# The product with the reciprocal roots moved to GpSimd in a reordered step of a token mixer, and an output copy put behind the first gathers

## The chip, the cores and the metric

One core of a Trainium2 chip runs the whole program. The metric is the device time of one execution in microseconds, from runs on the chip; the profile is of one execution.

## The reference

The model is a block of three parts on 8192 tokens of 256 channels (8 sequences of 1024): half a mixture of experts, a token mixer of the kind RWKV-6, and half the same mixture of experts again, each behind a layer norm and each added to its input.

- Mixture: the router picks 2 of 16 experts per token. An expert takes at most 1280 rows, in order of arrival; the rest is dropped. An expert is a layer of 256 to 1024 with exact GELU and one of 1024 to 256; the results are weighted by the gates and added up.
- Mixer: from the normed row x and the row before it, xx = x(t-1) - x(t), five mixtures are made, x + xx * (maa + m), with m from a small tanh network. They give r, k, v, a gate g and a decay w = exp(-exp(...)) per channel. Per head of 64 channels a state S is updated by S = w * S + k v, and y = r (S + u k v). Then y is normed per head, scaled by ln_g and ln_b, multiplied by g, and multiplied by Wo.

## The kernel before

The program is a row of stages: constants, `route` (norm, router and scatter of rows into slots of the experts, for the first mixture), `experts` "a", `mix_and_route` (the mixer, and the router of the second mixture), `experts` "b". In a stage each engine has its own list of instructions, in an order written out by hand, and the engines wait for one another by semaphores. SP is SyncE's queue of DMAs; the indirect DMAs are issued by GpSimd (POOL).

**The mix stage** works on 16 groups of 512 tokens. In step s five groups are in work: X = s + 2 is loaded and normed, F = s + 1 is mixed and projected, L = s goes through the levels, K = s - 1 gets its outputs, R = s - 2 is routed; and Z = s - 3 gets its slots and is scattered. Inside a group the recurrence is solved in chunks of 128 tokens by seven levels of halving: `level(L, n)` on PE is 64 small products (32 in level 7); on DVE `take` (called by `keep`) copies a part of them under a mask, and `factors` multiplies r and k by decays of the level, two products of 128x512. Level n + 1 on PE waits for the masked copy of level n and the factors of level n - 1; the factors of level n wait for level n + 1, since they are made in place. Between the levels PE's list holds the other groups' work: `narrow`, `project`, `values`, `rate_and_gate` (the second layers of the decay and gate networks, of F and of L, in two halves), `turn_in`, `turn_keys` and `turn_route` (transposes), `updates`, `inside` and `across` (state updates and outputs of K), `variances`, `output` (the product with Wo). Results go through four PSUM banks, m_B, in a fixed order; whoever reads a bank sets it free.

The path of K's outputs: ACT copies them to `Y` and squares them to `Y2` (`outputs`); PE means the squares (`variances`); ACT makes the reciprocal root by Ln and Exp in `Y2` (`deviations`); `normal` multiplies `Y` by it; ACT applies ln_g and ln_b (`affine`); `gated` multiplies by the gate into `yg`; PE multiplies by Wo (`output`); `add_out` adds the residual. GpSimd's list holds `totals` (products of decays), `mix_add` (a sum of 128x512 for each of ten mixtures; DVE's `mix_in` makes the summand in a ring of three), the roots of both norms, and the scatters. ACT's `decays` makes the decays out of what DVE's `clamp` left, and `arrived` copies the turned rows of X.

**The last expert.** In `experts` the rows of each expert go through in blocks of 512, 512 and 256 rows, in units of 256. PE's `up` and `down` products run in chunks of 128 hidden channels; ACT does GELU, DVE splits the result into a high and a low part (`split_h`) for exactness, and reads out finished units (`out`). Finished units are added to rows of `acc` in memory by indirect DMAs. For the last expert of the second mixture this is done otherwise: when all earlier additions have landed, GpSimd fetches the rows of `acc` (`fetch`) into `sums`, DVE adds them to the result (`merge`, in line with the splits), and GpSimd writes the sums to the output (`write`). All rows that the last expert doesn't touch come from a copy of `acc` to the output, eight DMAs of 1 MB each that SP issues as soon as the earlier additions have landed; the first `write` waits until the copy has landed (`copied`).

Of the kernel before, what the change touches and what calls it, by code (L numbers as in the profile page):

```python
# [7 lines left out]
ALU = mybir.AluOpType  # L8
# [469 lines left out]
def experts(nc, S, tag):  # L478

    with ExitStack() as ctx:  # L480
# [99 lines left out]
        with nc.Block() as block:  # L580
            @block.sync
            def _(sp):
                def weights(i, u, k):
                    if due(part(i, u, k)):
                        sp.wait_ge(w_split[k % 2], part(i, u, k))
                    e = i * 2 + u
                    src = w1_d[e][:, k, :] if k < 2 else w2_d[e][:, (k - 2) * 4:(k - 1) * 4, :]
                    sp.dma_start(staged(k), src).then_inc(w_loaded[k % 2], 16)

                def load(i, u, b, ks=range(DC)):  # L590
                    m = units(b)[-1]
                    if due(i * NU + (u - 1) * UNITS + m + 1):
                        sp.wait_ge(xp_free, i * NU + ((u - 1) * UNITS + m + 1))
                    e = i * 2 + u
                    n0, n1 = b * FULL // BLK, (b * FULL + SIZES[b]) // BLK
                    for j in range(QUADS):
                        for k in ks:
                            cs = slice(k * P + j * BLK, k * P + j * BLK + BLK)
                            sp.dma_start(xq[b][j * BLK:(j + 1) * BLK, k, :].rearrange("i (n d) -> i n d", d=BLK),  # L599
                                         x_d[e][:, n0:n1, cs]).then_inc(xq_loaded[b], 16)  # L600

                def load_tails(i, u):
                    if due(i * NU + (u - 1) * UNITS):
                        sp.wait_ge(xp_free, i * NU + (u - 1) * UNITS)
                    sp.dma_start(tails[u][:, :, :], tail_d[i * 2 + u][:, :, D:ROW]).then_inc(tails_loaded[u], 16)

                def bias(i, u):
                    if due(i * NU + (u - 1) * UNITS):
                        sp.wait_ge(out_ready, i * NU + (u - 1) * UNITS)
                    sp.dma_start(b2[u][:, :], S.b2[i * 2 + u].partition_broadcast(P)).then_inc(b2_loaded[u], 16)  # L610

                for k in range(2):
                    weights(0, 0, k)
                load(0, 0, 0, (0,))
                load_tails(0, 0)
                for k in range(2, 4):
                    weights(0, 0, k)
                load(0, 0, 1)
                bias(0, 0)
                load(0, 0, 2)  # L620

                def step(i, first, last):
                    for u in range(2):
                        if not (last and u == 1):
                            i1, u1 = (i, 1) if u == 0 else (i + 1, 0)
                            for k in range(2):
                                weights(i1, u1, k)
                            load(i1, u1, 0)
                            load_tails(i1, u1)
                            bias(i1, u1)  # L630
                            for k in range(2, 4):
                                weights(i1, u1, k)
                            load(i1, u1, 1)
                            load(i1, u1, 2)

                loop_with_ends(sp, E // 2, step)
                if tag == "a":
                    sp.wait_ge(S.kept, 16 * (KEEPS + 2))
                if END:
                    for m in range(UNITS):  # L640
                        sp.wait_ge(stored[m], (E - 1) * 32)
                    n = T // PARTS
                    for j in range(PARTS):
                        sp.dma_start(S.out[j * n:(j + 1) * n, :], S.acc[tag][j * n:(j + 1) * n, :]).then_inc(copied, 16)
                    sp.wait_ge(copied, PARTS * 16)
# [289 lines left out]
def mix_and_route(nc, S):  # L935

    with ExitStack() as ctx:
# [189 lines left out]
        with nc.Block() as block:  # L1127
# [20 lines left out]
            def _(dve):  # L1148
# [94 lines left out]
                def state(g):  # L1243
                    filled(dve, "U", g)
                    hold(dve, tot_done, g * 7 + 7)
                    filled(dve, "Y1", g - 1)
                    u = bank("U", g)[:, :].rearrange("p (q r n) -> p q r n", r=2, n=N)
                    for q in range(chunks(g)):
                        hold(dve, state_done, states(g) + 2 * q)
                        at = g % 2 * GQ + q  # L1250
                        for r in range(2):
                            dve.scalar_tensor_tensor(
                                out=St[:, at + 1, r, :], in0=St[:, at, r, :],
                                scalar=whole[g % 2][:, r * GQ + q:r * GQ + q + 1], in1=u[:, q, r, :],
                                op0=ALU.mult, op1=ALU.add).then_inc(state_done, 1)
                    dve.wait_ge(state_done, states(g) + 2 * chunks(g))
                    dve.sem_inc(free[fills["U", g][0]], 1)

                def normal(g):
                    dve.wait_ge(dev_ready, g + 1)  # L1260
                    dve.tensor_tensor(Y[:, :, :], Y[:, :, :], Y2[:, :, :], ALU.mult).then_inc(yr_ready, 1)

                def gated(g):
                    dve.wait_ge(affine_ready, g * 2 + 2)
                    filled(dve, "O1", g - 1)
# [65 lines left out]
                    drains(dve.tensor_tensor(pex[:, :, :].rearrange("p (q k) e -> p q k e", k=TOPK), ohk,  # L1331
                                             pC.unsqueeze(2).to_broadcast([P, GQ, TOPK, E]), ALU.mult), "C", g)

                def assign(g):
                    u, w = g % 2, g % RING
                    drained(dve, "C", g)
                    c(dve.tensor_reduce(pos[:, :, :].rearrange("p q k -> p (q k)"), pex[:, :, :], AX.X, ALU.add))
# [11 lines left out]
                    c(dve.reciprocal(gt[:, :, 0], den[:, :]))  # L1349
                    c(dve.tensor_copy(row[w][:, :, TOKEN].bitcast(U32), S.token[:, tiles(g)]))  # L1350
                    c.settle()
                    c(dve.tensor_tensor(gt[:, :, 1], gt[:, :, 0], ex[u][:, :], ALU.mult))
                    c(dve.tensor_copy(row[w][:, :, FIRST], ef[u][:, :, 0]))
                    c.settle()
# [31 lines left out]
                for s in STEPS:  # L1386
# [17 lines left out]
                        clamp(F, 0)  # L1404
                    if live(K):
                        state(K)
                    factors(L, 2)
                    keep(L, 3)
                    if live(F):
                        clamp(F, 1)  # L1410
                    if live(Z):
                        assign(Z)
                    factors(L, 3)
                    keep(L, 4)
                    if live(F):
# [7 lines left out]
                    factors(L, 4)  # L1423
                    keep(L, 5)
                    if live(K) and not live(L):
                        normal(K)
                    if live(R):
                        choose(R)
                    if live(K) and live(L):
                        normal(K)  # L1430
                    factors(L, 5)
                    keep(L, 6)
                    factors(L, 6)
                    if live(R) and live(L):
                        places(R)
                    if live(K):
                        gated(K)
                    if live(X):
                        for m in range(2):
                            mix_in(X, m)  # L1440
# [11 lines left out]
            def _(pool):  # L1452
                def totals(g):
                    pool.wait_ge(w_ready, g + 1)
                    for l in range(LEVELS):
                        if l:
                            pool.wait_ge(tot_done, g * 7 + l)
                        if l + 1 < LEVELS:
                            hold(pool, rp_done, (g - 1) * 7 + l + 2)
                            hold(pool, ks_done, (g - 1) * 7 + l + 2)  # L1460
                        else:
                            hold(pool, state_done, states(g - 1))
                        to = part_of[l + 1] if l + 1 < LEVELS else whole[g % 2]
                        pool.tensor_tensor(to[:, :], pieces(l)[:, :, 0], pieces(l)[:, :, 1],
                                           ALU.mult).then_inc(tot_done, 1)

                def mix_add(g, m):
                    f, k = mix_of(m)
# [42 lines left out]
                for s in STEPS:  # L1511
# [19 lines left out]
                            mix_add(F, m)  # L1531
                    if live(Z):
                        scatter(Z, (1,))
                    if live(L):
                        pool.wait_ge(prod_ready, L * 8 + 7)
                    if live(Z):
# [13 lines left out]
            def _(act):  # L1550
# [132 lines left out]
                for s in STEPS:  # L1683
# [15 lines left out]
                        normalise(X)  # L1699
                    if live(L):  # L1700
                        gates(L, 1)
                    if live(X):
                        arrived(X)
                    if live(F):
                        decays(F)
                    if live(K):
                        outputs(K)
                    if live(R) and not live(L):
# [25 lines left out]
            def _(pe):  # L1734
# [234 lines left out]
                for s in STEPS:  # L1969
# [15 lines left out]
                    idle_last(L, 3)  # L1985
                    if live(F):
                        mixes_of(F, range(6, 8))
                    rate_and_gate(F, L, 0)
                    if live(L):
                        level(L, 2)  # L1990
                    if live(R) and live(L):
                        turn_route(R)
                    if live(F):
# [2 lines left out]
                    if live(L):  # L1996
                        level(L, 3)
                    rate_and_gate(F, L, 1)
                    if live(X):
                        turn_in(X)  # L2000
                    if live(K):
                        inside(K)
                    if live(F):
                        mixes_of_rest(F, 0)
                    if live(L):
# [227 lines left out]
```

## Time and profile before

| | us |
|---|---|
| three runs | 3022.47, 3028.73, 3029.22 |
| median | 3028.73 |
| the profiled execution | 3023.81 |
| its span, first to last instruction | 3022.1 |
| mix stage | about 1175 to 2070 |
| experts of the second mixture | from 2074 on |

Over the span PE is busy 90%, DVE 64%, ACT 55%, GpSimd 36%; the mean granted clock of TensorE is 0.974. How to read the rows below: times are in microseconds from the start of the span. In a timeline a row is a run of like instructions: its start, its length, engine, line, operation, what it writes and reads, how many; in square brackets the idle time of the engine in front of it and what ended that. The tiles have their prefix: m_ in the mix stage, be_ in the second experts' stage. L1763 are the levels on PE, L1922 the products of `rate_and_gate`, L1228 and L1239 the two products of `factors`, L1215 `take`, L1185 `mix_in`, L1261 `normal`, L1266 `gated`, L1471 `mix_add`, L1788 the transposes, L1942 `output`, L780 `fetch`.

### The profile page before, as it was taken

The numbers are of one execution on the slowest core, as the hardware profiler recorded it, in microseconds if no ns is written. First come the engines' busy times: TensorE is split into PE (matmuls) and PEld (weight loads), VectorE is DVE, ScalarE is ACT, GpSimd is POOL, SyncE is SP. The second block draws the span as 40 slices with busy tenths as digits, with TensorE's granted clock in tenths as the row PEclk, the third lists the DMA queues.
The fourth block names the chain that finished last, engine by engine and source line by source line (L and its number), as shares of the span: only waits on it lengthen the run. The fifth ranks groups of instructions, "written<-read, shape, count | busy, mean of one in ns | idle before, by whom it ended". The sixth has DMA issues, their size and how long they took to land. (4 is left out here: it accounts for less than half of the span.)

```text
span 3022.1 us, 63559 instructions
## 1 busy us (share of the span) xinstructions
PE 2723.2 (90%) x21994; PEld 2170.5 (72%) x21994; DVE 1927.3 (64%) x4588; ACT 1649.1 (55%) x2813; POOL 1090.7 (36%) x1011
## 2 busy tenths in 40 slices
PE   6636999999999995899999999984999999999997
PEld 6625888888888883465656565653888888888886
DVE  5644666666666653578878888754666666666664
ACT  5514656656656652355555565542656656656663
POOL 2671322322322323334555556432232232232233
PEclk9999999999999997999999999996999999999998
DMA  9935544545544526301111111015445445445444
GB/s 338 316 117 119 89 82 90 89 81 89 89 80 89 90 37 186 143 16 44 34 54 37 52 37 51 33 44 116 81 86 95 79 87 94 81 85 94 82 67 150
DMA packets 541567, 281.23 MB, mean 93 GB/s; under 512 B 398487, under 2 KB 503707, under 8 KB 541056
## 3 DMA queue, kind: packets, MB, share of 16 engines
q1 hardware_dynamic: 479200, 202.41, 26.9%
q0 software_dynamic: 57888, 75.16, 14.5%
q8 instruction: 128, 2.10, 0.3%
q10 hardware_dynamic: 4224, 0.52, 0.1%
q14 instruction: 127, 1.04, 0.1%
HBM read 150.57 MB, written 146.41 MB: 98 GB/s over the span
## 5 line engine op out<-in xcount | busy, mean ns | idle before, releaser
L769 POOL DMA_INDIRECT acc_a<-ae_ob,ae_to x160 | 259.5, 1622 | 676.5 <-ACT ae_ob L718 568.9
L769 POOL DMA_INDIRECT acc_b<-be_ob,be_to x150 | 243.7, 1625 | 639.7 <-ACT be_ob L718 589.8
L736 ACT ACTIVATE be_h<-be_pH,b 128x512 f32<-128x512 f32 (+1 forms) x384 | 236.7, 616 | 363.9 <-PE be_pH L663 327.2
L736 ACT ACTIVATE ae_h<-ae_pH,b 128x512 f32<-128x512 f32 (+1 forms) x384 | 236.5, 616 | 346.4 <-PE ae_pH L663 327.8
L1471 POOL TENSOR_TENSOR m_xf<-m_tmp,m_xT 128x512 f32<-128x512 f32 x160 | 179.7, 1149 | 195.6 <-DVE m_tmp L1185 91.2
L1500 POOL DMA_INDIRECT slots_b<-m_row,m_sidx x128 | 135.6, 1060 | 213.4 <-issue 157.2
L1763 PEld LDWEIGHTS m_PP<-m_RP,m_KS 64*64 64x64 f32 x6656 | 120.4, 140 | 71.4 <-issue 70.6
L470 POOL DMA_INDIRECT slots_a<-ar_row,ar_sidx x128 | 125.9, 984 | 99.6 <-issue 73.2
L663 PE MATMUL ae_pH<-ae_xT0h,ae_w_0h 128*128 128x512 f32 (+1 forms) x256 | 88.3, 345 | 72.5 <-DVE ae_xT0l L845 71.4
L1763 PE MATMUL m_PP<-m_RP,m_KS 64*64 64x64 f32 x6656 | 135.5, 227 | 14.3 <-DVE m_A L1215 14.3
L1185 DVE SCALAR_TENSOR_TENSOR m_tmp<-m_B,m_ch,m_xx 128x512 f32<-128x512 f32 x160 | 113.9, 740 | 37.6 <-PE m_B L1873 27.6
L1228 DVE TENSOR_TENSOR m_RP<-m_RP,m_tot 128x512 f32<-128x512 f32 x96 | 76.9, 801 | 76.9 <-PE m_PP L1763 74.9
L690 PE MATMUL be_pO<-be_w,be_hT3h 128*128 128x512 f32 x320 | 118.4, 400 | 4.5 <-DVE be_hT3l L862 4.3
L690 PE MATMUL be_pO<-be_w,be_hT0h 128*128 128x512 f32 x320 | 118.7, 401 | 1.5 <-DVE be_hT0l L862 1.4
L690 PE MATMUL ae_pO<-ae_w,ae_hT0h 128*128 128x512 f32 x320 | 118.5, 401 | 1.3 <-DVE ae_hT0l L862 1.2
L663 PE MATMUL be_pH<-be_xT0h,be_w_0h 128*128 128x512 f32 (+1 forms) x256 | 88.4, 345 | 34.5 <-DVE be_xT0l L845 31.0
L690 PE MATMUL be_pO<-be_w,be_hT1h 128*128 128x512 f32 x320 | 117.3, 397 | 2.0 <-DVE be_hT1l L862 2.0
L690 PE MATMUL be_pO<-be_w,be_hT2h 128*128 128x512 f32 x320 | 118.1, 399 | 0.0
L690 PE MATMUL ae_pO<-ae_w,ae_hT3h 128*128 128x512 f32 x320 | 117.2, 397 | 0.1
L690 PE MATMUL ae_pO<-ae_w,ae_hT1h 128*128 128x512 f32 x320 | 117.1, 397 | 0.0
L690 PE MATMUL ae_pO<-ae_w,ae_hT2h 128*128 128x512 f32 x320 | 117.0, 396 | 0.0
L862 DVE TENSOR_TENSOR ae_hT0l<-ae_h,ae_hT0h 128x512 fp32r<-128x512 f32 (+1 forms) x96 | 57.9, 603 | 91.2 <-ACT ae_hT0h L736 91.2
(346 smaller groups left out, 8722.4 us busy)
## 6 DMA issues: line engine op xcount, KB each, us to landing
ae_stage<-in_w SPq DMA_DIRECT2D x64, 512.0 KB, 3.6
be_stage<-in_w SPq DMA_DIRECT2D x64, 512.0 KB, 3.5
slots_a<-empty SPq DMA_DIRECT2D x5, 4160.0 KB, 25.0
slots_b<-empty SPq DMA_DIRECT2D x5, 4160.0 KB, 31.3
ae_xq<-slots_a SPq DMA_DIRECT2D x252, 64.0 KB, 2.7
be_xq<-slots_b SPq DMA_DIRECT2D x252, 64.0 KB, 2.6
ar_xin<-in_x SPq DMA_DIRECT2D x16, 512.0 KB, 10.2
m_xin<-acc_a SPq DMA_DIRECT2D x16, 512.0 KB, 5.0
```

What stands on the lines that cost most here:

```text
L470: pool.indirect_dma_start(S.slots[tag][:, :], bass.IndirectOffsetOnAxis(ap=sidx[u][:, q, k:k + 1], axis=0), row[u][:, q, :], None, bounds_ ...
L663: t = pe.matmul(pH[c % 2][:, 0:SIZES[b]], w1[u][a][:, k, f * P:(f + 1) * P], xT[(u * BLOCKS + b) % 2][z][:, k, 0:SIZES[b]], start=(n == 0) ...
L690: pe.matmul(to[:, q % 2, :], hT[s][HI][:, ts], w2[u][:, f, :, :].rearrange("p s d -> p (s d)"), start=(f == 0), stop=(f == FC - 1), skip_g ...
L736: t = act.activation(dst[:, 0:SIZES[b]], pH[c % 2][:, 0:SIZES[b]], ACT.Gelu, bias=S.b1[:, bass.ds(i * (2 * FC) + (u * FC + f), 1)])
L769: pool.indirect_dma_start(S.acc[tag][:, :], bass.IndirectOffsetOnAxis(ap=to[m][:, q:q + 1], axis=0), ob[m][:, q, :], None, bounds_check=T ...
L862: dve.tensor_tensor(hT[s][LO][:, 0:SIZES[b]], h32[c % 2][:, 0:SIZES[b]], hT[s][HI][:, 0:SIZES[b]], ALU.subtract).then_inc(h_split, 1)
L1185: drains(dve.scalar_tensor_tensor(out=tmp[m % TMP][:, :], in0=bank(f"M{m}", g)[:, :], scalar=ch[:, 1 + f, k:k + 1], in1=xx[g % 2][:, k, :] ...
L1228: dve.tensor_tensor(rp[:, :, 1, :], rp[:, :, 1, :], pieces(l)[:, :, 0:1].to_broadcast([P, DC * GT >> (l + 1), 1 << l]), ALU.mult).then_inc ...
L1471: pool.tensor_tensor(xf[f][:, k, :], tmp[m % TMP][:, :], xT[g % 2][:, k, 1:GT + 1], ALU.add).then_inc(mixed, 1)
L1500: pool.indirect_dma_start(S.slots["b"][:, :], bass.IndirectOffsetOnAxis(ap=sidx[w][:, q, k:k + 1], axis=0), row[w][:, q, :], None, bounds_ ...
L1763: t = pe.matmul(PP[c * N:c * N + N, h, to], ks[rows, r, ts], rp[rows, r, ss], start=True, stop=True, skip_group_check=True)
```

## The change

1. SP waits for the fetched rows of units 0 and 1 of the last expert before it issues the copy of `acc` to the output.
2. `normal` goes from DVE to GpSimd, between the second and third part of the scatter of Z. `gated` moves forward in DVE's list, from behind the factors of level 6 and `places` to a place ahead of them; in the last steps (no L) it stands ahead of `choose`.
3. `assign` is cut into `slots_of` (places and slot numbers) and `shares_of` (the gates); the first part moves ahead of the factors of level 2.
4. On PE the first half of `rate_and_gate` goes behind level 2, and `turn_in` behind `inside`. On ACT `decays` goes ahead of `arrived`.

```diff
@@ experts, block.sync @@
                     for m in range(UNITS):
                         sp.wait_ge(stored[m], (E - 1) * 32)
+                    for m in units(0):
+                        sp.wait_ge(fetched[m], 32)
                     n = T // PARTS
@@ mix_and_route, block.vector @@
-                def normal(g):
-                    dve.wait_ge(dev_ready, g + 1)
-                    dve.tensor_tensor(Y[:, :, :], Y[:, :, :], Y2[:, :, :], ALU.mult).then_inc(yr_ready, 1)
-
...
-                def assign(g):
+                def slots_of(g):
...
                     c(dve.tensor_copy(row[w][:, :, TOKEN].bitcast(U32), S.token[:, tiles(g)]))
                     c.settle()
+
+                def shares_of(g):
+                    u, w = g % 2, g % RING
                     c(dve.tensor_tensor(gt[:, :, 1], gt[:, :, 0], ex[u][:, :], ALU.mult))
...
                     if live(K):
                         state(K)
+                    if live(Z):
+                        slots_of(Z)
                     factors(L, 2)
                     keep(L, 3)
                     if live(F):
                         clamp(F, 1)
                     if live(Z):
-                        assign(Z)
+                        shares_of(Z)
                     factors(L, 3)
...
                     if live(K) and not live(L):
-                        normal(K)
+                        gated(K)
                     if live(R):
                         choose(R)
-                    if live(K) and live(L):
-                        normal(K)
                     factors(L, 5)
                     keep(L, 6)
+                    if live(K) and live(L):
+                        gated(K)
                     factors(L, 6)
                     if live(R) and live(L):
                         places(R)
-                    if live(K):
-                        gated(K)
@@ mix_and_route, block.gpsimd @@
+                def normal(g):
+                    pool.wait_ge(dev_ready, g + 1)
+                    pool.tensor_tensor(Y[:, :, :], Y[:, :, :], Y2[:, :, :], ALU.mult).then_inc(yr_ready, 1)
...
                     if live(Z):
                         scatter(Z, (1,))
+                    if live(K):
+                        normal(K)
                     if live(L):
                         pool.wait_ge(prod_ready, L * 8 + 7)
@@ mix_and_route, block.scalar @@
+                    if live(F):
+                        decays(F)
                     if live(X):
                         arrived(X)
-                    if live(F):
-                        decays(F)
@@ mix_and_route, block.tensor @@
-                    rate_and_gate(F, L, 0)
                     if live(L):
                         level(L, 2)
+                    rate_and_gate(F, L, 0)
...
                     rate_and_gate(F, L, 1)
+                    if live(K):
+                        inside(K)
                     if live(X):
                         turn_in(X)
-                    if live(K):
-                        inside(K)
```

## Rows read from the trace of the kernel before

**Rows 1.** PE by stretch: its length, PE's busy time, granted clock, DMA share, GB/s

```profile
1526.11:1576.56 50.45, 47.16 (x727) 0.97 0.13 44
1535.80:1539.20 3.40, 3.40 (x72) 0.50 0.02 5
1576.56:1625.41 48.85, 45.84 (x735) 1.00 0.15 46
1724.67:1773.63 48.96, 45.66 (x727) 1.00 0.14 45
```

**Rows 2.** PE's waits from 1290 to 1960: us in total, times, longest

```profile
PE m_B L1922 <- DVE m_tmp L1185: 16.2, 13, 1.4
...
PE m_B L1942 <- DVE m_yg L1266: 8.7, 13, 0.7
PE m_B L1922 <- DVEq L1257: 3.8, 6, 0.7
PE m_PT L1788 <- ACT m_KR L1565: 3.8, 8, 0.6
```

**Rows 3.** Timeline of PE, parts of two mix steps

```profile
1564.38 1.16 PE L1763 MATMUL m_PP<-m_RP,m_KS 64*64 64x64 f32 x64
...
1567.77 1.15 PE L1763 MATMUL m_PP<-m_RP,m_KS 64*64 64x64 f32 x32
...
1586.02 1.14 PE L1922 MATMUL m_B<-m_twg,m_dgw 64*128 64x256 f32 x8 [1.12 <-DVE m_tmp L1185]
...
1594.50 1.14 PE L1922 MATMUL m_B<-m_twg,m_dgw 64*128 64x256 f32 x8 [0.71 <-DVEq L1257]
```

**Rows 4.** Timeline of DVE, the same steps

```profile
1557.27 1.14 DVE L1228 TENSOR_TENSOR m_RP<-m_RP,m_tot 128x512 f32<-128x512 f32 x1
1558.33 1.57 DVE L1239 TENSOR_TENSOR m_KS<-m_KS,m_tot 128x512 f32<-128x512 f32 x1
...
1564.31 1.23 DVE L1261 TENSOR_TENSOR m_Y<-m_Y 128x1024 f32<-128x1024 f32 x1
1565.61 0.69 DVE L1228 TENSOR_TENSOR m_RP<-m_RP,m_tot 128x512 f32<-128x512 f32 x1
...
1584.04 1.32 DVE L1215 COPY_PREDICATED m_A<-m_lev,m_PP 128x512 f32<-128x512 int32 x1
...
1586.45 0.75 DVE L1185 SCALAR_TENSOR_TENSOR m_tmp<-m_B,m_ch,m_xx 128x512 f32<-128x512 f32 x1 [0.58 <-POOL m_xf L1471]
```

**Rows 5.** Timeline of POOL, the same steps

```profile
1556.78 2.58 POOL L1471 TENSOR_TENSOR m_xf<-m_tmp,m_xT 128x512 f32<-128x512 f32 x2 [3.68 <-DVE m_wl L1177]
...
1572.34 2.13 POOL L1471 TENSOR_TENSOR m_xf<-m_tmp,m_xT 128x512 f32<-128x512 f32 x2 [3.33 <-DVE m_tmp L1185]
```

**Rows 6.** Timeline of ACT, the Exp of the reciprocal root

```profile
1561.82 1.06 ACT L1602 ACTIVATE m_Y<-m_Y 128x1024 f32<-128x1024 f32 x1
```

**Rows 7.** Timeline of PE in the last expert

```profile
2974.16 0.50 PE L690 MATMUL be_pO<-be_w,be_hT1h 128*128 128x512 f32 x1 [1.96 <-DVE be_hT1l L862]
...
2984.33 0.80 PE L690 MATMUL be_pO<-be_w,be_hT3h 128*128 128x512 f32 x1 [4.33 <-DVE be_hT3l L862]
```

**Rows 8.** PE by stretch, columns as in rows 1, behind its long hole

```profile
2983.00:2990.00 7.00, 5.67 (x16) 0.51 0.27 94
```

**Rows 9.** Timeline of SP's queue: the issues of the copy

```profile
2955.77 5.15 SPq L644 DMA_DIRECT2D out<-acc_b  x8
```

**Rows 10.** SP's waits: the wait for the copy at the end

```profile
SPq L580 <- DMA out<-acc_b: 24.4, 1, 24.4
```

**Rows 11.** The line of the gathers: ns min/median/max, first and last start, landing

```profile
L780 POOL DMA_INDIRECT be_sums<-acc_b,be_to x10: 1007/1012/1240, 2956.7 to 2988.8; - x10
...
DMA to landing us min/median/max: 2.9/19.8/22.7
```

**Rows 12.** Timeline of POOL: the last unit's write

```profile
3012.56 0.97 POOL L791 DMA_INDIRECT out<-be_ob,be_to  x1 [5.93 <-DVE be_ob L887]
```

**Rows 13.** PE's waits from 1960 to 2078, columns as in rows 2

```profile
PE m_B L1942 <- DVE m_yg L1266: 9.3, 3, 4.9
```

## The prediction

> **What bounds the kernel now.** I read the views in this order: the busy time and granted clock by stretch, who waited for whom on PE, then one step of the mix stage on PE, DVE, POOL and ACT in order of time, and last the end of the program. The change touches two places only: the mix stage (16 groups of tokens, one started per step) and the last expert.
>
> In the mix stage PE is the bound, with holes. A step takes 48.85 us, of which PE is busy 45.84; every second one is of the other parity (three state updates instead of four) and takes 48.96 at full clock, but 50.45 where the granted clock falls to 0.50 for 3.4 us [rows 1]. There are six such falls in the 13 steady steps, each right behind the longest hole, of nearly 1.4 us. Over 14 steps the holes that the change aims at are 16.2 us (gate product waits for DVE to empty its bank), 8.7 (output product waits for yg), 3.8 (second gate product waits for the state) and 3.8 (turn waits for the normalised rows): 32.5 us [rows 2]. That is 0.67 a time ahead of the output; ahead of the first and the second gate product one step shows 1.12 and 0.71 [rows 3].
>
> At the end DVE executes merge(0) and merge(1) in line with the splits that PE needs. They wait for gathered rows of `sums`, so PE stands 1.96 us and then 4.33 us [rows 7], after which the clock is at 0.51 for 7 us [rows 8]. The gathers are slow because the 8 MB copy to the output runs at that time: it is issued at 2955.8 and ends 24.4 us after its last issue, at 2985.3 [rows 9, 10]; gathers land after 19.8 us in the median, 2.9 at best [rows 11].
>
> **End: the copy behind the first gathers.** SP now waits for the four gathers of units 0 and 1. The first is issued at 2956.7, the others behind it at some 1.3 us each (1.01 of one and 0.3 of idle), so the fourth at 2960.8; without the copy beside it I give it the best landing, 2.9 us, so 2963.7. Both merges, which stand on DVE behind the sums of their units' outputs, then find their rows. PE gets back 1.96 + 4.33 = 6.3 us, and the clock stays up: 5.67 us of work at 0.51 would take 2.9, so 2.8 more. Together 9.1. Nothing is queued behind SP's wait but the copies. They start 8 us later and end at about 2993 if they take the same 29.5 us. The writes of the first four units, eight at 1.3 us, then end at about 3003.5; the last unit's write moves from 3012.56 [rows 12] to 3003.5. The two meet, so the cover is just used up: each us by which the copy takes longer costs a us. Bounds: 9.1, and 5 if the copy ends 4 us later than I have it. The gathers of units 2 and 3 now run under the copy; with the worst landing of 22.7 us they come by about 2989, about when merge(2) is due now less the 9 us. **I take 9.0.**
>
> **Mix: level 2 ahead of the gate product, inside ahead of turn.** On PE the first gate product (`rate_and_gate(F, L, 0)`) waited 1.12 us for DVE's mix_in. Level 2 now stands in front. It needs the masked copy of level 1 on DVE, which begins at 1584.04 and takes 1.32 [rows 4]; with some 0.1 of hand-over PE goes on at about 1585.35, against 1584.90 when it became free: 0.45 of hole instead of 1.12. Then the gate product's bank is free and it costs no wait. But the 0.67 won is not kept: the second gate product ends its wait on the state update, whose time DVE sets. Its hole grows from 0.71 to 1.38. So this reorder alone gives nothing in such a step unless DVE is earlier too. In the steps of the other parity the state is done about half a us sooner, and the turn's hole (eight times, 3.8 in all [rows 2]) goes, because inside, which needs nothing late, stands ahead of it: **0.2 for such a step**. `slots_of` (some 1 us of small operations) and the move of `decays` ahead of `arrived` lie in waits of DVE and ACT for PE, DVE's for levels 3 and 4; I cost them at nothing, and at up to 0.2 per step if the cover is gone, because the rest of the mixes needs the bank that clamp(F, 1) empties.
>
> **Mix: the product on GpSimd, gated earlier.** DVE loses 1.23 us per step [rows 4] and GpSimd gains one product of 128x1024. A sum of 128x512 there takes 1.07 (two in 2.13 [rows 5]); twice that is 2.15. It starts when ACT's Exp ends, 1562.9 [rows 6], and GpSimd is idle then. What does it hold up? Two products of two SBUF tiles on DVE, 0.69 each when alone, took 1.14 and 1.57 while GpSimd did two sums, which themselves took 2.58 instead of 2.13 [rows 4, 5]: the times fit only if each waited for the other's whole instruction. The last third of choose(R) (counts and running sums, all of two SBUF tiles) falls under the product. The trace shows no such small operation beside a GpSimd product. Bounds: nothing, or the whole 2.15. The nearest row is that of the large products, so I take the small ones as held too: from about 1563.2 to 1565.2; about 1 us of choose remains, so it ends at 1566.3 and level 5's factors start there instead of 1565.6. The masked copy follows, level 7 begins at about 1568.3 instead of 1567.77: **0.53 lost**. The old product was no burden to PE there: the factors also waited for level 6, which ended at 1565.5 [rows 3]. `gated` then runs at 1568.2 to 1569.4, under level 7, and is done before PE asks: the hole of 0.67 is gone. Net **0.15 per step**; were the small operations not held, 0.67, some 7 us more in 14 steps.
>
> The Trainium skill ("SBUF — State Buffer", section on the two separate sides) says that the port pair shared by VectorE and GpSimd is an exclusive lock for a whole instruction, and counts a VectorE operation with two SBUF inputs among those that take it. By that rule small operations are held like large ones, so it gives the 0.15 and not the 0.67; the two stretched products agree with it, and no run here yet shows the small ones.
>
> DVE also starts the next mix_in about 0.55 earlier (no gated in front of it), so GpSimd starts its sums, totals and roots that much earlier, and PE's step 0.15: a lead of **0.4**. It shortens DVE's 0.58 wait for GpSimd ahead of mix_in [rows 4], hence the state, hence the second gate hole (1.38 to about 1.0). So a step of the one parity gains 0.15 + 0.4 = 0.55, one of the other 0.75; 13 steady steps: **8.5**.
>
> **The clock.** The fall followed holes of nearly 1.4 us in six steady steps and never one of 1.12 or less. The largest hole forecast is 1.0, so I let the falls go: 50.45 − 48.96 = 1.49 each, **8.9**. Bounds 0 and 8.9.
>
> **First and last steps.** The two first steps have larger holes still at the gate product; I take **1** from them, bounds 0 and 3. In the drain the output waits 9.3 us for yg in three steps [rows 13]. There gated comes earlier, in two of them ahead of choose, but GpSimd's product is 0.9 us longer on the path. I take a third, **3.4**; bounds 0 and 7.
>
> **Sum.** 9.0 + 8.5 + 8.9 + 1 + 3.4 = 30.8. The profiled execution took 3023.8 (span 3022.1), so 2993. Of the three runs shown two lie 5 us above it, at 3029; I don't know why, and lay the forecast between, at **2996**, own range 2989 to 3002.
>
> **Rivals.**
> - *The holes only move and the falls of the clock stay* (or sit in another step). For it: the second gate hole could be 1.38 without the lead. Against: the lead. It leaves 21.9 of gain: 3002 to 3007.
> - *The small operations aren't held*: 7 more, 2987 to 2991. For it: no row shows them held.
> - *The copy sets the end*: 4 less at the end and so 2997 to 3003; for it, the cover is just used up.
> - *Slower: the product gets in front of DVE's factors of level 5.* If it begins late, at 1565.4 instead of 1563, both factors wait for its whole 2.15, level 7 starts about 2.1 late, and the output about 1.4 later than now. 14 steps: 20 us; a hole of 2.1 is beyond those that a fall followed: 14 x 1.49 = 21 more. Less 12.4 (end and drain) and 5 (lead): about 3048. It decides from about 0.8 us of delay, where the hole at level 7 (0.53 and the delay) comes near 1.4. Against: ACT's Exp ends 2.6 us before level 6 does, and nothing moved makes it later.
> - *The edits do nothing*: the gathers are as late without the copy, and all holes come back elsewhere: 3024 to 3029.
>
> **Chances.** Forecast 0.50; falls stay 0.25; small operations not held 0.08; copy sets the end 0.08; nothing 0.05; slower 0.04. The range takes in all but the last two: 2985 to 3010. About 0.3% (9 us) can be told from no change: faster 0.91, same 0.05, slower 0.04.
>
> **What would show it.** In the changed trace: gathers of units 0 and 1 landing in about 3 us and merges without a wait; PE without a fall of the clock in the last expert; a hole of some 0.45 ahead of level 2, about 1.0 ahead of the second gate product, none ahead of the output, about 0.5 ahead of level 7; DVE's running sums stretched by the product; steps of about 48.2 us at a granted clock of 1.00. A step that stays above 48.8, or falls of the clock as often as before, makes the forecast wrong by 9 us; a copy that ends behind 2995 makes the end wrong.

## The result, and the profile after

The changed kernel takes 2999.5 us (median of four runs, 2993.6 to 3002.0) against 3025.7 for the kernel before (four runs, 3022.5 to 3029.2): ratio 0.991, 95% interval 0.9888 to 0.9932. It is faster, and it lies in the range forecast around 2996. Its profiled execution took 2993.6 us; its span is 2991.9 against 3022.1, so 30.2 us are to be found in the two traces.

First the mix stage by stretch. Before: the 13 steady steps and the drain behind them (columns as in [rows 1]).

```profile
1277.95:1921.73 643.78, 601.63 (x9453) 0.98 0.12 40
1921.73:2074.26 152.53, 110.97 (x1571) 0.86 0.13 45
```

The same two stretches after, and then the first four steady steps, and the seventh and eighth:

```profile
1274.67:1905.95 631.28, 594.48 (x9453) 1.00 0.13 41
1905.95:2053.38 147.43, 109.24 (x1571) 0.88 0.14 47
...
1274.67:1322.19 47.52, 43.73 (x705) 1.00 0.01 2
1322.19:1369.59 47.40, 45.53 (x726) 1.00 0.08 24
1369.59:1417.37 47.78, 45.83 (x734) 1.00 0.13 42
1417.37:1465.76 48.39, 45.62 (x726) 1.00 0.15 46
...
1563.83:1612.90 49.07, 46.10 (x735) 1.00 0.14 46
1612.90:1661.55 48.65, 45.87 (x727) 1.00 0.14 45
```

All six falls of the clock are gone: each of the 13 steps has 1.00, the seven not shown too. But from the fifth step on they alternate: two neighbours take 49.07 + 48.65 = 97.7 us, and before, at full clock, 48.85 + 48.96 = 97.8 [rows 1]. They average 48.9, which by the prediction's own sign (steps that stay above 48.8) makes the forecast wrong there. The rows show a gain at full clock only in the first steps. In us, by where it came from, beside the terms of the forecast:

| part of the span | forecast | measured |
|---|---|---|
| up to the level 0 that begins the first steady step | 1.0 | 3.3 (1277.95 to 1274.67) |
| 13 steady steps, falls of the clock | 8.9 | 8.9 (all six gone, at the forecast's 1.49 each) |
| 13 steady steps, the rest | 8.5 | 3.6 (12.5 − 8.9) |
| drain | 3.4 | 5.1 (152.53 to 147.43) |
| second experts without the end | 0 | 1.7 |
| end: first gather to last write | 9.0 | 7.6 (57.12 to 49.55) |
| sum | 30.8 | 30.2 |

So the sum came out by terms that missed in opposite directions, which is luck. The 3.3 of the first row hold a fall of the clock, 6.8 us long at 1218.4 in the trace before, which the trace after does not have. The kernel with the end alone (below), whose mix stage is that of before, does not have it either: that gain is not the change's.

PE's waits in the mix stage after, 1290 to 1960 (columns as in [rows 2]):

```profile
PE m_PP L1770 <- DVE m_A L1217: 26.5, 41, 1.6
PE m_B L1929 <- DVEq L1259: 10.6, 11, 1.2
```

The holes ahead of the output product, the first gate product and the turn [rows 2] have left the list; levels 2 and 7 (line 1770) and the second gate product (line 1929, waiting for the state on DVE) stand in their place. One step on PE, with level 2 at 1572.77, the second gate product at 1582.08, level 7 at 1604.87 and the output product at 1607.99:

```profile
1572.77 1.16 PE L1770 MATMUL m_PP<-m_RP,m_KS 64*64 64x64 f32 x64 [0.60 <-DVE m_A L1217]
...
1582.08 1.14 PE L1929 MATMUL m_B<-m_twg,m_dgw 64*128 64x256 f32 x8 [1.22 <-DVEq L1259]
...
1604.87 1.15 PE L1770 MATMUL m_PP<-m_RP,m_KS 64*64 64x64 f32 x32 [0.58 <-DVE m_A L1217]
...
1607.99 1.99 PE L1949 MATMUL m_B<-m_Wo,m_yg 128*128 128x256 f32 x8
```

The same step on DVE and then on POOL. On DVE, line 1309 counts the choices, line 1264 is gated, line 1187 is mix_in; on POOL, line 1470 is the product, 1505 a scatter of slots, 1476 the sums of the next mix.

```profile
1574.03 0.75 DVE L1187 SCALAR_TENSOR_TENSOR m_tmp<-m_B,m_ch,m_xx 128x512 f32<-128x512 f32 x1 [0.89 <-POOL m_xf L1476]
...
1599.66 2.27 DVE L1309 TENSOR_TENSOR m_cnt<-m_oh 128x64 f32<-128x64 f32 x1
...
1604.62 1.21 DVE L1264 TENSOR_TENSOR m_yg<-m_Y,m_G 128x1024 f32<-128x1024 f32 x1
```

```profile
1599.40 2.44 POOL L1470 TENSOR_TENSOR m_Y<-m_Y 128x1024 f32<-128x1024 f32 x1 [0.91 <-ACT m_Y L1609]
...
1608.93 2.13 POOL L1476 TENSOR_TENSOR m_xf<-m_tmp,m_xT 128x512 f32<-128x512 f32 x2 [2.26 <-DVE m_tmp L1187]
1611.22 0.99 POOL L1505 DMA_INDIRECT slots_b<-m_row,m_sidx  x1 [0.15 <-PE m_B L1880]
```

The count, 0.224 us alone, takes 2.27 and ends when the product does (1601.93 and 1601.84): a small operation of DVE is held for the whole product. gated is done long before PE asks for yg. And mix_in waits 0.89 for GpSimd, not less than the 0.58 of [rows 4] but more.

The end, in two fences: the copy's issues on SP's queue, the line of the gathers with its landings, POOL's first gather and its writes of the finished units; then PE's clock in the stretch that holds both early merges (at 2946.24 and 2950.40).

```profile
2941.03 5.62 SPq L646 DMA_DIRECT2D out<-acc_b  x8
...
L782 POOL DMA_INDIRECT be_sums<-acc_b,be_to x10: 1007/1010/1110, 2934.1 to 2956.2; - x10
...
DMA to landing us min/median/max: 2.8/6.0/17.3
...
2934.10 1.11 POOL L782 DMA_INDIRECT be_sums<-acc_b,be_to  x1 [3.20 <-issue]
...
2971.40 1.31 POOL L793 DMA_INDIRECT out<-be_ob,be_to  x1 [14.20 <-issue]
...
2983.65 0.97 POOL L793 DMA_INDIRECT out<-be_ob,be_to  x1 [0.30 <-issue]
```

```profile
2945.00:2952.00 7.00, 7.00 (x36) 1.00 1.00 344
```

The copy begins behind the first gathers, PE has no hole and keeps its clock while the DMA engines are full. The first write goes out 37.3 us after the first gather, and ten of them follow each other at 1.3 us. Before, the last unit's write waited 5.93 us for DVE [rows 12]; now it waits only for its turn. On DVE the last merge begins 44.65 us after the first gather (2978.75):

```profile
2978.75 0.88 DVE L889 SCALAR_TENSOR_TENSOR be_ob<-be_ob,be_gate,be_sums 128x256 f32<-128x256 f32 x2 [0.17 <-DVE be_ob L881]
```

Before, it began at 3010.81, 54.1 behind the first gather at 2956.7 [rows 11]. That path gained 9.4 and the writes 7.6, so about 2 of the gain went to the queue of writes behind the copy.

### The profile page after: what moved, and what is told of

The parts are those of the page before. It is cut to its first block and busy times, and to the rows that moved or that the text cites. A ratio compares the mean times of both kernels' runs of the same rounds, so it can differ in the third digit from the quotient of the medians.

```text
span 2991.9 us, 63573 instructions
## 1 busy us (share of the span) xinstructions
PE 2707.6 (90%) x21994; PEld 2156.7 (72%) x21994; DVE 1936.0 (65%) x4572; ACT 1649.5 (55%) x2813; POOL 1146.2 (38%) x1027
## 5 line engine op out<-in xcount | busy, mean ns | idle before, releaser
L1505 POOL DMA_INDIRECT slots_b<-m_row,m_sidx x128 | 150.9, 1179 | 155.7 <-issue 142.0
L864 DVE TENSOR_TENSOR be_hT0l<-be_h,be_hT0h 128x512 fp32r<-128x512 f32 (+1 forms) x96 | 57.8, 602 | 89.5 <-ACT be_hT0h L738 89.5
```

The costliest lines, as they stand in the source:

```text
L864: dve.tensor_tensor(hT[s][LO][:, 0:SIZES[b]], h32[c % 2][:, 0:SIZES[b]], hT[s][HI][:, 0:SIZES[b]], ALU.subtract).then_inc(h_split, 1)
L1505: pool.indirect_dma_start(S.slots["b"][:, :], bass.IndirectOffsetOnAxis(ap=sidx[w][:, q, k:k + 1], axis=0), row[w][:, q, :], None, bounds_ ...
```

## The experiments

The theory after the result: the end and the falls are worth what the traces show; the steady steps gain nothing at full clock because GpSimd, not DVE, is late for the next mix; and its product costs more there than it frees on DVE. The rivals: the reorders lengthened the second gate hole by themselves; or the gain at the end is what counts and the mix edits cancel each other. Times are medians, and the ratios with their intervals are against the kernel before on the same chip (3023.0, 3022.3 and 3021.9 us in the three sets, 3025.7 in that of the result). Two kernels of different sets are therefore compared by their ratios and by stretches of their traces, not by their medians.

**The end alone**, added to the kernel before:

```
+ for m in units(0):
+     sp.wait_ge(fetched[m], 32)
```

> The kernel before, with nothing but SP's wait for the fetched rows of units 0 and 1. If the end is a matter of the copy alone: PE without a hole or a fall of the clock in the last expert, and about 9.3 us less than before (ratio 0.997), all of it behind the start of the last expert; the mix stage keeps its steps of 48.9 and 50.4. If the gathers of the changed kernel were early for another reason (the mix stage that ends elsewhere): no gain, ratio 1.000.

3014.6 us, 0.9978 (0.9968 to 0.9987). First gather to last write 50.1 us, 7.0 less than before; the steady steps take 643.71, as before, with their six falls. By the trace the end is worth 7 and not 9; the interval of the ratio, 4 to 10 us, can't decide that.

**The product back on DVE**, the rest as changed. GpSimd's call goes; on DVE:

```
  if live(K) and not live(L):
+     normal(K)
      gated(K)
  if live(R):
      choose(R)
+ if live(K) and live(L):
+     normal(K)
```

> The changed kernel with the product back on DVE behind choose; gated stays early. If GpSimd's product only holds up DVE's counting (2.27 us for an operation of 0.22) and gated's early place is what closes the output's hole: the hole of 0.58 ahead of level 7 goes, none comes at the output, and the kernel is 4 to 8 us faster than the changed one (ratio to before about 0.988 to 0.990). If relieving DVE of 1.23 us per step is what pays: steps longer by up to 1.2, some 16 us slower than the changed kernel (ratio about 0.996).

2985.3 us, 0.9885 (0.9868 to 0.9901): some 8 us faster than the changed kernel by the two ratios, 9.0 by the spans of the profiled executions (2982.9 and 2991.9). The steady steps take 7.4 us less than after and the drain, with 142.56 us, 4.9 less; the end takes 1.8 more. PE's row for the steady steps, and PE's and DVE's waits in the later ones (1470 to 1905 and 1466 to 1905):

```profile
1275.80:1899.65 623.85, 594.07 (x9453) 1.00 0.13 41
...
PE m_PP L1771 <- DVE m_A L1217: 11.9, 18, 0.9
PE m_B L1930 <- DVEq L1259: 8.9, 9, 1.2
...
DVE m_tmp L1187 <- POOL m_xf L1479: 10.1, 18, 0.9
```

The same rows of the changed kernel:

```profile
PE m_PP L1770 <- DVE m_A L1217: 17.1, 27, 0.8
PE m_B L1929 <- DVEq L1259: 8.9, 9, 1.2
...
DVE m_tmp L1187 <- POOL m_xf L1476: 10.0, 18, 0.9
```

The holes ahead of one of the levels go (27 to 18 of them): that is level 7, which waited behind the held count. What does not go is the wait of mix_in for GpSimd (10.1 and 10.0) and the second gate hole: the product isn't what makes GpSimd late there.

**The reorders alone**: product and gated at their old places, the copy as before.

```
- gated(K)     # behind factors(L, 5)
+ normal(K)    # on DVE, behind choose(R)
...
+ gated(K)     # behind places(R)
```

> The kernel before with the new order alone (level 2 ahead of the gate product, inside ahead of turn, slots and decays moved); product, gated and the copy as before. If the split of the longest hole ends the falls of the clock: no fall in the steady steps, steps of about 48.9 of either parity, about 9 us less than before (ratio 0.997), with the output's hole of 0.67 still there. If the falls ended because of the output's hole: falls as before, ratio 1.000.

3009.8 us, 0.9966 (0.9953 to 0.9979). The steady steps keep full clock, and the output product waits again (PE's waits from 1322 to 1905, DVE's from 1466 to 1905):

```profile
1275.98:1906.59 630.61, 592.53 (x9453) 1.00 0.13 41
...
PE m_B L1947 <- DVE m_yg L1266: 8.2, 12, 0.7
PE m_B L1927 <- DVEq L1257: 9.6, 10, 1.2
...
DVE m_tmp L1185 <- POOL m_xf L1476: 5.2, 9, 0.6
```

With 630.61 us the reorders by themselves give all of the steady steps' gain (after: 631.28). The second gate hole of 1.2 is theirs too: the first rival holds. The second does not, since this kernel gains without the end. But mix_in's wait for GpSimd is still that of [rows 4], 0.6 in every second step; the 10 us in 18 waits of the two kernels above come with the early gating, wherever the product is made. Against this kernel, gating early without GpSimd's product (the kernel above) gains 6.8 us in 13 steps: 0.5 a step.

**The product on GpSimd alone**: gated at its old place, no reorder, the copy as before.

```
- normal(K)    # DVE, ahead of and behind choose(R)
...
+ normal(K)    # POOL, behind scatter(Z, (1,))
```

> The kernel before with nothing but the product moved to GpSimd; gated at its old place behind the factors of level 6. If GpSimd's product holds up the counting: a hole of 0.5 to 0.6 ahead of level 7, the output's hole of 0.67 stays, each of 14 steps 0.5 longer and the drain 2 longer, so 7 to 10 us slower than before (ratio 1.003). If taking work off DVE pays: level 7 and the output earlier, 10 us faster (ratio 0.997).

3027.8 us, 1.0017 (1.0007 to 1.0026): a loss of some 5 us, less than the 7 to 10 expected. The count is held as in the changed kernel (median 2264 ns over all 16). The holes of 1.35 ahead of the gate product are back in every second step (1322 to 1905), and yet only one fall of the clock begins in the 13 steps, in place of six, which makes up for part of the loss. (The first step also has the end of a fall that began just ahead of it.) mix_in waits 5.2 us in 9 waits for GpSimd here as well (1484 to 1929): GpSimd's product doesn't lengthen that wait.

```profile
1282.27:1929.36 647.09, 599.53 (x9454) 0.99 0.12 40
...
PE m_B L1920 <- DVE m_tmp L1185: 14.8, 12, 1.4
```

One of six holes of 1.35 drew a fall here, and five of six before. So the length of the longest hole alone does not decide whether the clock falls.

**The slower rival**: GpSimd's product behind its wait for level 6.

```
- if live(K): normal(K)
  if live(L): pool.wait_ge(prod_ready, L * 8 + 7)
+ if live(K): normal(K)
```

> The changed kernel with GpSimd's product behind its wait for level 6, so that it begins some 2.5 us later, beside DVE's factors of level 5 instead of the counts. The rival of the prediction that ended slower: factors held for up to 2.15 us, level 7 about 2 late instead of 0.6, the output with a hole of about 1.4; 15 to 20 us slower than the changed kernel without falls of the clock, up to 40 with them. If GpSimd's and DVE's large products shared the port without holding each other: within 5 us of the changed kernel.

3036.7 us, 1.0049 (1.0035 to 1.0063), slower than before; its span, 3029.2, is 37 us longer than that of the changed kernel. POOL, DVE and PE in one step, then PE's steady steps:

```profile
1620.53 2.34 POOL L1470 TENSOR_TENSOR m_Y<-m_Y 128x1024 f32<-128x1024 f32 x1 [3.61 <-PE m_PP L1770]
...
1620.54 2.88 DVE L1230 TENSOR_TENSOR m_RP<-m_RP,m_tot 128x512 f32<-128x512 f32 x1 [1.39 <-PE m_PP L1770]
...
1624.80 1.86 PE L1770 MATMUL m_PP<-m_RP,m_KS 64*64 64x64 f32 x32 [2.09 <-DVE m_A L1217]
...
1277.95:1940.66 662.71, 606.54 (x9453) 0.98 0.12 39
```

DVE's factors begin 0.01 us behind GpSimd's product and are held for all of it (0.69 becomes 2.88). Level 7 waits 2.09, and the steady steps take 31.4 us more than after. The clock fell in seven of the 13 steps.

**Three of the reorders undone** in the changed kernel: inside behind turn, decays behind arrived, slots_of beside shares_of.

```
- if live(K): inside(K)      # PE, ahead of turn_in(X)
...
+ if live(K): inside(K)      # behind it; so decays and slots_of
```

> The changed kernel with inside and turn, decays and arrived, and the slots put back in their old order; level 2 ahead of the gate product, product, gated and the copy as changed. If these three edits are worth 0.2 in every second step and nothing else: the same as the changed kernel within 3 us. If the split of slots or the order of decays costs the bank of the rest mixes: up to 3 us faster. If they matter for the falls of the clock: up to 10 us slower.

3002.0 us, 0.9931 (0.9917 to 0.9945), an interval that overlaps that of the changed kernel; steady steps 633.66 against 631.28. The first of them has a fall of the clock (granted 0.97); the other twelve are at 1.00 and take 584.82 against 583.76, so the three edits are worth about 1 us there. Level 2 ahead of the gate product is thus the one order that this kernel and that of the reorders alone share. That it took the falls away is likely and not shown: it was not run alone, and the product alone, without any reorder, also lost five of the six.

**Late GpSimd, tested directly.** What lies between its two sums in the fence above is the scatter at 1611.22. It is moved ahead of the sums, first in the kernel with the product on DVE, then in the changed one:

```
- scatter(Z, (2,))
+ scatter(Z, (2, 3))         # POOL, ahead of mix_add(X, 0), mix_add(X, 1)
...
- scatter(Z, (3,))           # between the sums
```

> The kernel with the product on DVE and gated early, and with the fourth part of the scatter next to the third, ahead of the sums of the mixtures 0 and 1. If GpSimd's queue (sums, scatter, sums, totals, roots) makes DVE wait 0.9 us for its sum and so sets the hole of up to 1.2 ahead of the second gate product: that wait falls to 0 to 0.3, the hole by as much, and the steps by 0.4 to 0.7: 5 to 8 us faster than without the move. If DVE's own work sets that hole: no change.

> The changed kernel (product on GpSimd) with the fourth part of the scatter next to the third and nothing else. If GpSimd's queue sets the hole ahead of the second gate product here too: DVE's wait of 0.9 for GpSimd's sum goes, steps of about 48.2 instead of 48.9, 6 to 9 us faster than the changed kernel. If the product, which stands in the same queue, delays the scatter so far that the sums come late all the same: within 3 us of the changed kernel.

With the product on DVE: 2977.9 us, 0.9852 (0.9835 to 0.9868), with the shortest mix stage of all the kernels run but one. Its steady steps and the waits of PE in the later ones (1470 to 1905):

```profile
1277.60:1892.64 615.04, 595.22 (x9454) 0.99 0.13 42
...
PE m_PP L1769 <- DVE m_A L1217: 13.4, 19, 0.8
PE m_B L1928 <- DVEq L1259: 0.4, 1, 0.4
```

In the changed kernel: 2991.2 us, 0.990 (0.9883 to 0.9918). DVE's wait for GpSimd falls from 10.0 to 0.3 us, and PE waits for nothing but the levels:

```profile
1280.88:1902.29 621.41, 593.92 (x9453) 1.00 0.13 42
...
PE m_PP L1768 <- DVE m_A L1217: 18.1, 27, 0.8
...
DVE m_tmp L1187 <- POOL m_xf L1476: 0.3, 1, 0.3
```

In both the second gate hole (8.9) is gone with GpSimd's lateness, and the 13 steps lose 8.8 and 9.9 us. That is with a fall of the clock in the first step of each of these two executions, which those that they are compared with do not have; over the other twelve steps it is 11.1 (576.32 to 565.25) and 10.6 (583.76 to 573.15). That is where the gain of the steady steps had gone. The difference between the two, 7.9 us in these twelve steps or 0.7 a step, is again the product's. The total of the second shows less, some 3 us by the ratios (0.990 and 0.991), since its profiled execution lost 6.2 us ahead of the steady steps (they begin at 1280.88), where the clock was low for longer.

**The copy behind unit 0's gathers alone**, with the product on DVE, once without and once with the early scatter:

```
- for m in units(0):
-     sp.wait_ge(fetched[m], 32)
+ sp.wait_ge(fetched[0], 32)
```

> The kernel with the product on DVE and gated early, but SP waits for unit 0's rows alone. There the last unit's result was made 6 us before its write was issued: the copy, about 32 us long, sets the end. If so, the copy starts 2.7 us earlier and the last write comes 2 to 3 us earlier, with unit 1's rows still in time (no hole on PE). If the gathers of unit 1 fall under the copy: a hole of some us at merge(1), and nothing won or a few us lost.

> Product on DVE, gated early, scatter early, and SP's wait for unit 0's rows alone. From the first gather to the last write it was 47.7 us with unit 0 alone and 51.3 with both; if that is kept, 3 us less than with the scatter early and both units (ratio to before 0.984). If the total is set otherwise: the same, 0.985.

2986.3 us, 0.9885 (0.9869 to 0.9901), and 2975.5 us, 0.9853 (0.9835 to 0.987). First gather to last write falls from 51.3 to 47.7 and from 50.9 to 47.8. The copy begins some 3 us earlier, and the end is now some 9.3 us shorter than before (57.12), about what DVE's path alone had gained in the changed kernel; the last unit's write waits for DVE again (rows of the first of the two kernels):

```profile
2976.13 0.97 POOL L792 DMA_INDIRECT out<-be_ob,be_to  x1 [1.03 <-DVE be_ob L888]
```

The totals don't show it (2985.3 and 2986.3; 2977.9 and 2975.5), so this edit is inconclusive by time. The last of these kernels beats both the kernel before, by 46 us, and the changed one, by some 17 by the ratios (0.9853 and 0.991).

## Why the prediction was right, and where it failed

**End, 9.0 forecast, 7.6 measured.** The steps up to the copy came as written: gathers at 2.8 us at best, merges without a wait, no hole on PE, clock 1.00. DVE's path gained 9.4 where 9.1 were worked out. The copy's 29 us were right too (SP issues it at 2941.03 and waits 23.5 for it behind the last issue, so to 2970.15). What was short was the cover: the first write starts 1.25 after the copy has landed, and the first eight take 10.97 where 8 x 1.3 were allowed, so the last unit's write comes about 2 us later than DVE alone would let it. That is the rival "the copy sets the end" at half its price.

**Mix, the reorders.** Level 2's hole was forecast at 0.45 and is 0.60. The forecast left its own hand-over out of the sum: 1584.04 + 1.32 + 0.1 is 1585.46 and not 1585.35, so 0.56, and the second gate hole without a lead is then 0.71 + 0.56 = 1.27. It is 1.22, where 1.0 was forecast with the lead. The gate product and the turn lost their holes. slots_of and decays, with the order of inside, are worth about 1 us together, so they cost nothing, as taken.

**Mix, the product: 0.15 gain a step forecast, a loss of 0.05 measured.** The small operations are held (0.224 to 2.27 us), so that rival is refuted. The lock rule of the Trainium skill ("SBUF — State Buffer", section on the two separate sides) agrees with this trace for operations of 64 elements as for 512. Level 7 opens by 0.58 where 0.53 was forecast. But the product takes 2.44, not 2.15, and by the experiments it costs 0.57 a step (631.28 − 623.85 over 13) while gating early, with the product left on DVE, gains 0.52 (630.61 − 623.85 over 13). Moving the product was thus no gain in the steady steps, and in the drain it cost 4.9.

**The step that failed** is the lead: "DVE also starts the next mix_in about 0.55 earlier (no gated in front of it), so GpSimd starts its sums, totals and roots that much earlier", taken at 0.4 a step, 5.2 of the 8.5. The time freed on DVE does not reach GpSimd. mix_in at 1608.10 first stands 0.55 us for PE's product:

```profile
1608.10 0.75 DVE L1187 SCALAR_TENSOR_TENSOR m_tmp<-m_B,m_ch,m_xx 128x512 f32<-128x512 f32 x1 [0.55 <-PE m_B L1880]
```

It then starts 4.80 us ahead of the next level 0 (at 1612.90), where before it started 5.05 ahead (1571.51 and 1576.56):

```profile
1571.51 1.40 DVE L1185 SCALAR_TENSOR_TENSOR m_tmp<-m_B,m_ch,m_xx 128x512 f32<-128x512 f32 x2
```

GpSimd behind it also has a scatter between the sums, after as before. So DVE's wait for GpSimd grew from 0.58 to 0.89 where it should have shrunk by 0.4: the time that DVE had free ahead of mix_in became a longer wait, and the second gate hole, which the reorders had lengthened, stayed at 1.22. The term of 8.5 came to 3.6, and that in the first four steady steps: GpSimd's first scatter goes out at 1392, and DVE's wait for GpSimd adds up to 0.4 us in the third of them, 0.8 in the fourth and 1.1 in the fifth. The runs with the scatter ahead of the sums show the cause: that wait goes, and with it the hole. (The other terms of the 8.5: 0.15 a step for the product came to a loss of 0.05, as said, and the reorders, put at 0.2 in every second step or some 1.4 us, are worth about 4 beside the falls in the kernel that has them alone: 643.78 − 630.61 − 8.9.)

**The clock, 8.9 forecast, 8.9 by the count**, but the reason given does not hold, so this term is in part luck. The prediction has six falls behind holes of nearly 1.4 us. In the trace before, five followed holes of 1.35 and the one in the first steady step a hole of 2.68; and the hole of 1.35 in the step at 1724.67, whose clock stayed at 1.00 [rows 1], drew none. The changed kernel's first steady step has a hole of 2.16 and full clock too:

```profile
1734.12 1.14 PE L1922 MATMUL m_B<-m_twg,m_dgw 64*128 64x256 f32 x8 [1.35 <-DVE m_tmp L1185]
```

```profile
1285.17 1.16 PE L1770 MATMUL m_PP<-m_RP,m_KS 64*64 64x64 f32 x64 [2.16 <-DVE m_A L1217]
```

The kernel with the product alone keeps six holes of 1.35 and one fall, and holes of 2.1 drew a fall in seven of 13 steps. All six falls are gone after; what else decides besides the hole stays open.

**First steps and drain**, 1 and 3.4 forecast, 3.3 and 5.1 measured: the first by a fall of the clock less, which no step of the forecast had and which an unchanged mix stage also lost once. The drain's one hole left for yg is 4.5 us, from 9.3 in three [rows 13].

**The slower rival** is a real mechanism: it comes when the product is placed behind level 6. It was priced at 3048 and costs 3037, in part because the falls came in seven steps and not in all. That ACT's Exp is early enough for it not to come by itself was right.

## What to carry to other kernels

Before moving an elementwise product from VectorE to GpSimd, look for what VectorE does with two SBUF operands in that time: here an operation of 0.224 us was held for the whole product. When an edit frees time on one engine, follow it to the next engine's queue: here GpSimd's queue had a scatter between two sums, and moving that one call was worth 9 to 10 us in the 13 steps, where the whole change had won 3.6 there at full clock. Where a bulk copy shares DMA with small fetches that an engine in the middle of its work waits for, start the copy behind the fetches that are needed first and no later.

## What the runs showed of the hardware

A sum of 64 elements per partition on VectorE takes 0.224 us alone and 2.27 us beside a GpSimd product of 128x1024 that began 0.26 us before it; a VectorE product that begins 0.01 us after GpSimd's takes 2.88 us in place of 0.69. GpSimd's product itself takes 2.33 us at the shortest and 2.44 in the median. In a dense stream of matmuls a hole of 1.35 us in every second step was followed by 3.4 us at half the granted clock five times of six in one kernel and once of six in another; a hole of 2.16 in the changed kernel was not. With the DMA engines full for 7 us (344 GB/s) PE was busy throughout at full clock.
